# The mixer's first products: an earlier, split store of the GNN result, an earlier Sqrt, the key weights' low half on VectorE and the projection turned later

## What was changed

- The store of `acc` goes in two parts: tiles 0 to 7 once they are added, tiles 8 and 9 at the end. It now counts to 64 instead of 32.
- ScalarE begins the mixer's stage with a Sqrt on the constant column, and waits for the constants after the first root and the high half of Wk.
- VectorE aggregates the statistics of group 0 before the constants; those of groups 1 and 2 come after the split of group 0.
- VectorE makes the low half of Wk in one operation, in place of GpSimd in four; GpSimd waits for the store of `acc` instead.
- TensorE turns group 0 and directly behind it group 1, with no projection in between. The projection is turned behind group 2, after the first four products, and VectorE keeps it after its part of those four. Before TensorE's diagonal that first writes bank 2 it waits for the kept projection.

```diff
--- before.py
+++ after.py
@@ -72,6 +72,7 @@
 FEATURE_EPS = 1e-4
 LN_EPS = 1e-5
 XN, MEAN = 0, 1
+GNN_STORED = 64
 LAND = 2
 EXACT_COUNTS = 1 << 12
 
@@ -960,9 +961,10 @@
                                 load_columns()
                                 for p0, p1 in ((0, EVEN), (EVEN, P)):
                                     sp.dma_start(m.xm[p0:p1], xn_dram[p0:p1]).then_inc(m.xm_loaded, 16)
-                sp.wait_ge(out_added, EXPERTS * T)
-                for p0, p1 in ((0, EVEN), (EVEN, P)):
-                    sp.dma_start(gnn_dram[p0:p1], acc[p0:p1]).then_inc(m.gnn_stored, 16)
+                for t0, t1 in ((0, T - 2), (T - 2, T)):
+                    sp.wait_ge(out_added, LAST * T + t1)
+                    for p0, p1 in ((0, EVEN), (EVEN, P)):
+                        sp.dma_start(gnn_dram[p0:p1, t0:t1], acc[p0:p1, t0:t1]).then_inc(m.gnn_stored, 16)
 
             @block.tensor
             def _(pe):
@@ -1424,7 +1426,7 @@
                     load_stack(1, 3)
                     for n in range(W2[0], BLOCKS):
                         load_block(n)
-                sp.wait_ge(m.gnn_stored, 32)
+                sp.wait_ge(m.gnn_stored, GNN_STORED)
                 for t in range(T):
                     if t < 4:
                         sp.wait_ge(y_turned, DEPTH * 2 * G)
@@ -1574,9 +1576,7 @@
                 nc.tensor.transpose(m.ps[:, 6, 0:DEPTH * CW], col_rows[:], m.ident[0:DEPTH * CW, 0:DEPTH * CW]).then_inc(cols_turned, 1)
                 for i in range(DEPTH):
                     if i == 0:
-                        turn_projection(i)
                         turn_rows(i, 0, 0)
-                        pe.wait_ge(projT_ready, i + 1)
                         turn_rows(i, 0, 1)
                     n = 0
                     for side, (block_n, _a) in enumerate(SIDES):
@@ -1595,6 +1595,8 @@
                                 last.then_inc(qk_summed, 1)
                                 if n == SQ_LAG:
                                     pe.wait_ge(eps_ready, 2)
+                                if i == 0 and n == SQ_LAG + K:
+                                    pe.wait_ge(projT_ready, 1)
                                 if n >= SQ_LAG:
                                     diagonal(i, n - SQ_LAG)
                                 for j, s in KEYS_IN_QK[n]:
@@ -1602,6 +1604,8 @@
                                 n += 1
                             if side == 0 and c == 0:
                                 turn_rows(i, 0, 2)
+                                if i == 0:
+                                    turn_projection(i)
 
                     pe.wait_ge(w_split, i * BLOCKS + (WV + 1))
                     wt = parts(WV)
@@ -1741,7 +1745,8 @@
 
                     return root, scale_and_shift
 
-                act.wait_ge(eps_ready, 1)
+                nc.scalar.activation(std[:, 0:1], m.eps_col[0:P, :], ACT.Sqrt)
+                act.drain()
                 for i in range(DEPTH):
                     def project(side, c):
 
@@ -1789,6 +1794,7 @@
                     if i == 0:
                         root(0)
                         weight_high(i, WK)
+                        act.wait_ge(eps_ready, 1)
                         act.wait_ge(cols_ready, 1)
                         scale_and_shift(0)
                         root(1)
@@ -1879,6 +1885,10 @@
             def _(vec):
                 for f in range(K):
                     vec.sem_inc(qk_stored[f], 64)
+                vec.wait_ge(m.xm_loaded, 32)
+                for t in range(GROUPS3[0][1]):
+                    last = nc.vector.bn_aggr(mv[:, t, :], st[:, t, :])
+                last.then_inc(var_ready, 1)
                 nc.vector.memset(halves[:].bitcast(F32), 0.0)
                 nc.vector.memset(eps_rows[:], FEATURE_EPS)
                 nc.vector.memset(eps_context[:], FEATURE_EPS * N)
@@ -1892,7 +1902,6 @@
                 vec.drain()
                 nc.vector.tensor_scalar(qk_bias[:].rearrange("p a l k -> p (a l k)"), all_cols[:, 4 * DEPTH * K:6 * DEPTH * K], NORM, None, ALU.mult)\
                     .then_inc(cols_ready, 1)
-                vec.wait_ge(m.xm_loaded, 32)
 
                 def norm_stats(i, half, g):
                     t0, t1 = GROUPS3[g]
@@ -1932,11 +1941,9 @@
 
                 for i in range(DEPTH):
                     if i == 0:
-                        norm_stats(i, 0, 0)
                         norm_group(i, 0, 0)
-                        keep_projection(i)
-                        norm_stats(i, 0, 1)
-                        norm_stats(i, 0, 2)
+                        vec.wait_ge(w_high, WK + 1)
+                        nc.vector.tensor_tensor(slots[SLOT[WK]][:, 1], landing[:], slots[SLOT[WK]][:, 0].bitcast(F32), ALU.subtract).then_inc(w_split, 1)
 
                     def key_maxima(j, t):
                         vec.wait_ge(ks_summed, i * NT + (j * T + t + 1))
@@ -1961,10 +1968,14 @@
 
                     if i == 0:
                         split_group(i, 0, 0)
+                        norm_stats(i, 0, 1)
+                        norm_stats(i, 0, 2)
                         norm_group(i, 0, 1)
                         norm_group(i, 0, 2)
                         split_group(i, 0, 1)
                     project_high(0, 0)
+                    if i == 0:
+                        keep_projection(i)
                     split_group(i, 0, 2)
                     project_high(0, 1)
                     project_high(0, 2)
@@ -2162,7 +2173,7 @@
                         pool.partition_all_reduce(k_all[:, j % 2, :], k_top[:, j % 2, :], P, MAX_REDUCE).then_inc(k_all_ready, 1)
 
                     if i == 0:
-                        weight_low(i, WK)
+                        pool.wait_ge(m.gnn_stored, GNN_STORED)
                         split_rows(i, 0)
                         split_rows(i, 1)
                     project_low(0, 0)
```

## What the kernel has to compute

```python
edge_index = jnp.stack([src, dst])
xn = _layernorm(x, axis=-1)
x = x + gnn(xn, ..., edge_index) + mix(xn[None], ...)[0]
x = x + ffn(_layernorm(x, axis=-1)[None])[0]

# mix, the part around the change (DEPTH 2, 8 heads of 64, 256 random features)
for i in range(DEPTH):
    y = layernorm(x, ln1_g[i], ln1_b[i])
    q = (y @ Wq[i] + bq[i]).reshape(B, N, HEADS, DIM_HEAD).transpose(0, 2, 1, 3)
    k = (y @ Wk[i] + bk[i]).reshape(B, N, HEADS, DIM_HEAD).transpose(0, 2, 1, 3)
    v = (y @ Wv[i] + bv[i]).reshape(B, N, HEADS, DIM_HEAD).transpose(0, 2, 1, 3)
    qp = softmax_kernel(q, proj[i], True)
    kp = softmax_kernel(k, proj[i], False)
    ...
```

## Where the time went without the edit

| | before |
|---|---|
| median of 3 runs | 1993.35 us (1992.03 to 2000.64) |
| profiled execution, own time | 1996.28 us |
| profiled span | 1994.5 us |
| TensorE matmul busy | 1817.4 us (91%) |
| TensorE weight load busy | 1500.1 us (75%) |
| VectorE busy | 865.9 us (43%) |
| ScalarE busy | 645.4 us (32%) |
| GpSimd busy | 616.1 us (31%) |
| mean granted TensorE clock | 0.973 |

### One profiled run, no edit

One profiled execution on the slowest core, in us unless ns is written; L12 is line 12 of the kernel. 1 busy time (PEld: TensorE's weight loads), 2 busy tenths in 40 slices (PEclk: granted clock), 3 DMA queues, 4 the chain that ended last, 5 costly groups with the idle time before them and its releaser, 6 DMA issues. The chain is left out here.

```text
span 1994.5 us, 26833 instructions
## 1 busy us (share of the span) xinstructions
PE 1817.4 (91%) x9484; PEld 1500.1 (75%) x9484; DVE 865.9 (43%) x1776; ACT 645.4 (32%) x1210; POOL 616.1 (31%) x507
## 2 busy tenths in 40 slices
PE   1798999999999999958999989999989998899993
PEld 1455788888888787847789877887768988778883
DVE  8996311111111146545565446222566554552236
ACT  7844211211111211016536523221364455222210
POOL 4004432423231333015321107433361210154422
PEclk9999999999999999979999999999999999999997
DMA  2168512213121666235702001011175020011102
GB/s 62 43 150 135 66 66 98 76 74 121 53 100 42 223 222 187 87 111 130 226 27 95 22 1 34 31 43 44 38 203 154 27 95 22 1 43 43 56 24 67
DMA packets 112020, 166.45 MB, mean 83 GB/s; under 512 B 42683, under 2 KB 60842, under 8 KB 110898
## 3 DMA queue, kind: packets, MB, share of 16 engines
q1 hardware_dynamic: 111913, 165.05, 28.8%
HBM read 103.24 MB, written 55.53 MB: 80 GB/s over the span
## 5 line engine op out<-in xcount | busy, mean ns | idle before, releaser
L773 PE MATMUL ps<-yT,wslot 128*128 128x500 f32 (+1 forms) x576 | 208.2, 361 | 9.3 <-ACT qpT L1785 6.1
L774 PE MATMUL ps<-yT,wslot 128*128 128x500 f32 (+1 forms) x576 | 206.6, 359 | 0.0
L775 PE MATMUL ps<-yT,wslot 128*128 128x500 f32 (+1 forms) x576 | 206.4, 358 | 0.0
L1016 PE MATMUL ps<-g,adj 125*128 125x512 f32 (+1 forms) x800 | 186.4, 395 | 1.7 <-DVEq L1151 1.2
L2136 POOL TENSOR_TENSOR wslot<-mix_landing,wslot 128x512 fp32r<-128x512 f32 x96 | 126.7, 1350 | 186.8 <-ACT wslot L1722 186.8
L1016 PEld LDWEIGHTS ps<-g,adj 125*128 125x128 f32 (+1 forms) x800 | 150.1, 188 | 38.1 <-DVEq L1151 1.6
L2141 POOL TENSOR_TENSOR hidT<-qpT,hidT 128x500 fp32r<-128x500 f32 (+1 forms) x96 | 102.9, 1075 | 214.1 <-DVE hidT L1926 214.1
L1785 ACT ACTIVATE qpT<-ps,all_cols 128x500 f32<-128x500 f32 (+1 forms) x96 | 58.0, 609 | 313.9 <-PE ps L775 266.8
L773 PE MATMUL ps<-parts,w 128*128 128x500 f32 (+1 forms) x384 | 135.4, 353 | 2.3 <-PEq L558 2.3
L774 PE MATMUL ps<-parts,w 128*128 128x500 f32 (+1 forms) x384 | 135.4, 353 | 0.0
L775 PE MATMUL ps<-parts,w 128*128 128x500 f32 (+1 forms) x384 | 135.4, 353 | 0.0
(11 more groups left out here) (291 smaller groups left out, 3689.4 us busy)
## 6 DMA issues: line engine op xcount, KB each, us to landing
mix_landing<-in_L_mix_W SPq DMA_DIRECT2D x16, 1024.0 KB, 5.1
qk_dram<-qk_parts SPq DMA_DIRECT2D x128, 125.0 KB, 2.4
g_dram<-staged SPq DMA_DIRECT2D x40, 256.0 KB, 2.0
u_dram<-staged SPq DMA_DIRECT2D x40, 256.0 KB, 2.0
g_in<-g_dram SPq DMA_DIRECT2D x40, 256.0 KB, 3.6
u_in<-u_dram SPq DMA_DIRECT2D x40, 256.0 KB, 2.7
k_stack<-qk_dram SPq DMA_DIRECT2D x8, 1250.0 KB
q_stack<-qk_dram SPq DMA_DIRECT2D x8, 1250.0 KB
```

Source lines behind the costliest of these rows:

```text
L773: nc.tensor.matmul(out, lhs_high, rhs_high, start=first, stop=False)
L774: nc.tensor.matmul(out, lhs_high, rhs_low, start=False, stop=False)
L775: return nc.tensor.matmul(out, lhs_low, rhs_high, start=False, stop=last)
L1016: last = nc.tensor.matmul(m.ps[0:counts.shape[1], t % 2, :], counts if exact else counts.bitcast(F32), part if exact else part.bitcast(F32 ...
```

## On the chip

About level: a run takes 0.42% less time than it did.

| | before | changed |
|---|---|---|
| median, 10 runs of each | 1995.38 us | 1986.19 us |
| range | 1992.03 to 2000.64 us | 1982.87 to 1989.88 us |
| ratio to before | | 0.9958, 95% interval 0.9945 to 0.9972 |
| profiled span | 1994.5 us | 1986.9 us |
| profiled execution, own time | 1996.28 us | 1988.76 us |

By the ratio the change is faster by 0.42%, about 8.4 us (the medians lie 9.2 us apart, within the interval's 5.6 to 11 us). The likeliest case of the prediction was 1988.6 us, 4.7 us under 1993.35, the median of the first three runs of the kernel before.

The account below looks back on a forecast made before the run. The prediction took a chain through the engines to bound the mixer's start and TensorE to bound everything from the first product on. Its one counted gain gave 1993.35 - 4.7 = 1988.6 us, in 1983.5 to 1993.5.

Parts of the forecast that it names:

- The likeliest case of the prediction: Whole kernel: 1988.6 us, in 1983.5 to 1993.5; within 0.5% 0.90, faster by over 0.5% 0.07, slower 0.03.
- TensorE is nearly idle there, and a chain through the engines sets the first product.: Start of the mixer: norms, transposes and splits through three engines set the first product at 899.71; TensorE stands nearly idle.
- The first link: Start of the mixer: group 0's transposes queued behind the projection's, which waited until 886.07; removal puts them 6.5 us earlier.
- GpSimd's low half of Wk.: VectorE makes this half ahead of the casts instead, from 880 to 882.8, giving back 2.7 us.
- Group 0 normed at about 880, its casts from 882.8 to 888, 0.9 us for statistics and root behind them.: On VectorE: casts run from 882.8 instead of 888.5; statistics and root take about 0.9 us where there was 0.16.
- Norm of group 1 in 2.4 us, first product at 895.0.: Norm from 889.0 to 891.4, then 16 transposes of 3.56 us; first product 4.7 us earlier.
- The table load of 1.28 us leaves the chain.: Start of the mixer: this load and the late root leave the chain, with the normed group at about 880.
- The later projection costs nothing.: It adds 0.85 us to VectorE; the diagonal waiting for it comes two products later than ready, so nothing was counted.
- The store of the last two tiles lands before GpSimd's first split.: End of the stage before: this store, a fifth of the old one, should land before that split.
- The sum, 4.7 us.: Whole kernel: 1993.35 - 4.7 = 1988.6 us, 0.24%, from the earlier first product.
- The term of the chain: Start of the mixer: the first product starts at 895.0 instead of 899.71, 4.7 us earlier.

Follow-up runs that it names:

- the second comparison: The changed kernel unaltered in eight more executions, run beside the kernel before; ratio 0.9957 (0.9941 to 0.9973), median 1984.22 us.

## Afterwards

### Why the prediction was right in direction and range, and low in size

The kernel went from 1995.38 to 1986.19 us, ratio 0.9958 (0.9945 to 0.9972), about 8.4 us. The main cause is the shorter chain at the start of the mixer's stage: from the last addition into `acc` to the first product by Wk it took 25.5 us before and 20.2 us after, in two profiles of the change alike. That is 5.3 us of the 8.4. Neither of the two edits that were run alone gives it, because two late links stood side by side: TensorE's transposes of group 0 waited until 886.07 for the projection, whose load was issued right behind the 2.5 MB store, and GpSimd was busy with the low half of Wk until 886.54 and could not split. Counted from TensorE's first operation of the stage, which leaves out the boundary between the stages, the chain went from 24.2 to 17.9 us; the boundary itself gave 1.0 us back.

- **TensorE is nearly idle there, and a chain through the engines sets the first product.** Right. In all eight profiles the first product came 10.2 to 10.7 us behind GpSimd's first split, wherever that stood: first split and first product came after TensorE's first operation at 13.5 and 24.2 us (before), 11.4 and 21.7 (split store alone), 9.2 and 19.6 (the low half back on GpSimd), 7.2 and 17.9 (the change).
- **The first link is the projection's wait, and taking the projection out of TensorE's front removes it.** Half right. The wait was real, but in the changed kernel the order on TensorE is not needed to remove it. With the projection back in front and all else changed, it was turned at 879.11, while VectorE still normed group 0, and the first product came 18.4 us after TensorE's first operation, 0.5 us later than with the change; the kernel took 1984.40 us (ratio 0.9971, 0.9960 to 0.9983). The split store is enough to end this wait: the load landed 2.1 us after its issue instead of 9.3 us. The prediction gave the store no share in the gain. With the change but the store all at the end the first product came 2.6 us later after TensorE's first operation (20.5 us), because GpSimd waits for the store instead.
- **GpSimd's low half of Wk.** The prediction saw it move and priced only its cost on VectorE (2.7 us estimated, 2.29 us measured). It did not say that this is the second late link, without which the rest could not be had. From the last addition to the first product, the late projection alone brought 2.6 us of 25.5 and the split store alone 1.3 us. With everything changed but this subtraction left on GpSimd, the first product came 1.7 us later after TensorE's first operation.
- **Group 0 normed at about 880, its casts from 882.8 to 888, 0.9 us for statistics and root behind them.** The casts ran from 882.88 to 888.00, and it took 0.91 us to the norm of group 1. The start at 882.88 is in part luck: the longer boundary put the end of the norm at 880.77, and the first cast then followed 2.1 us behind it instead of 2.8, as the subtraction took 2.29 us and not 2.7.
- **Norm of group 1 in 2.4 us, first product at 895.0.** The norm took 1.92 us, as GpSimd was nearly done with its splits, and the first product came at 894.13. In the kernel before the same four instructions took 2.64 us beside GpSimd's splits, and the norm of group 0 took 2.86 us where the low half of Wk was left on GpSimd. The Trainium skill's page "SBUF — State Buffer" (Who interferes with whom) says that VectorE's copies, casts and scalar operations can take a port pair that GpSimd shares and that one then blocks the other; the traces agree in that the norm was slower only beside GpSimd, 1.92 us against 2.64 and 2.86 us.
- **The table load of 1.28 us leaves the chain.** Right: it now starts with the stage, at 876.24, and the first root no longer waits for it behind the statistics. With the early statistics it is worth more than its own length, since the high and the low half of Wk hang on it too: between the kernel with the split store alone and the change with the low half of Wk left on GpSimd, the high half started 2.2 us sooner and the first product came 2.1 us sooner. No run has this part by itself. The page "ScalarE: Activation LUTs" (What ACT_TABLE_LOAD costs) of the Trainium skill gives 1283 ns for such a load, and the trace agrees with 1.28 us.
- **The later projection costs nothing.** Nearly right. It was kept at 910.26, and the diagonal that waits for it ran at 916.81. But its turn on TensorE now stands where that engine is busy, and the two diagonals around it start 4.25 us apart instead of 4.04 us, so it costs 0.2 us.
- **The store of the last two tiles lands before GpSimd's first split.** Right: GpSimd's wait ended with VectorE's cast and not with the store. But the split store has a price that was not foreseen: the issues for the last two tiles took 1.77 us instead of 0.77 us, and the boundary of the stages 2.3 us instead of 1.3 us. With the projection in front and the same split store it was 0.75 and 1.3 us in the one profile, so the price does not come every time.
- **The sum, 4.7 us.** The term of the chain was sized well: 5.3 us measured against 4.7. The step that failed is that the sum has this term alone, as if nothing else reached the end. Measured again beside the kernel before, the change gave 0.9957 (0.9941 to 0.9973), so some 3 us more than the chain are likely, though the interval reaches 5.4 us. Where they arise stays open. The stretch from the first product to the end was only 2.0 and 1.1 us shorter than before in the two profiles of the change. The granted clock moves that part by more than this: over 940 to 960 us it averaged 0.83 before and 0.92 and 0.83 in the two profiles of the change, and the second of these had a stretch of 30 us at 0.77 further on where the kernel before had 1.00. With the time at the lower clock level taken at half, the part behind the first product is 1059.4 us before and 1060.1 and 1057.2 us in the two profiles of the change, so no gain that both share shows there. By the clocks of all executions of the second comparison, an estimate gives 1 to 1.5 us of the 3 to the clock. Whether the earlier start makes stretches of low clock rarer as a rule, one profile of the kernel before cannot tell.

### What to carry to other kernels

When a wait on the chain is about to be removed, look at every engine that the next step needs and note when each comes free: here two links ended within 0.5 us of each other, and the two edits that were run alone gave 1.3 and 2.6 us where all together gave 5.3. A small load that is issued behind a large store inherits the store's time (9.3 us instead of 2.1), so move the store forward before reordering the work that waits for the load. To judge parts of such a change, measure the chain in the trace between two fixed events, which agreed within 0.1 us in the two profiles of the changed kernel, and not the total, which spread by 5 to 17 us between executions of one kernel.

### What the runs showed of the hardware

- The issue of a DMA on SyncE took longer while the 2.5 MB store was under way. The two issues for the projection took 2.88 to 2.89 us behind the whole store and 0.91 to 1.26 us behind the split one, and that of a bias row 1.43 us against 0.36 us. These lines are of before, then of the changed kernel:

```profile
875.45 2.89 SPq L1394 DMA_DIRECT2D proj<-in_L_mix_proj  x2
...
878.39 1.43 SPq L1398 DMA_DIRECT2D rows<-in_L_mix_bv  x1
```

```profile
877.20 0.36 SPq L1400 DMA_DIRECT2D rows<-in_L_mix_bv  x1
```

- The load of the projection itself (64 KB for each of its two DMAs) landed 9.3 us after its issue behind the whole store and 2.0 to 2.4 us behind the split one. The rows are of before, then of the changed kernel:

```profile
DMA to landing us min/median/max: 9.0/9.3/9.6
```

```profile
DMA to landing us min/median/max: 1.9/2.1/2.2
```

- The second pair of issues of the split store took 1.77 to 1.98 us in four profiles and 0.75 us in one, the kernel with the projection in front. The boundary of the stages went with it, 2.3 to 2.5 us against 1.3 us. No run tells why.
- Behind the first product, the time from there to the end spread by 8.6 us over eight profiles; with the time at the lower clock level (55.6 to 74.4 us) taken at half, by 3.2 us.
- One subtraction of 128 by 2048 took 2.28 to 2.29 us on VectorE with GpSimd idle, and 5.03 to 5.42 us on GpSimd in four pieces.
